# Gathering embedding rows by 128 instead of 104, with fewer of them ahead of the first scores

## The chip, the cores and the metric

The kernel runs on the 8 cores of one Trainium2 chip, each with its own 256 of the 2048 samples and no talk between cores. The metric is the device time of one execution in microseconds, that of the slowest core. Cores 0 to 3 are one die, cores 4 to 7 the other.

## The reference

A click-rate model. Per sample there are 13 dense numbers and 26 table indices, which give 39 fields of E = 64 numbers.

```python
dense_part = dense_input[:, :, None] * dense_embed[None]
sparse_part = sparse_embed[jnp.arange(N_SPARSE)[None, :], sparse_input]
all_input = jnp.concatenate([dense_part, sparse_part], axis=1).reshape(b, -1)
linear_out = all_input @ lin_w.T + lin_b
dnn_out = _dnn(all_input, ...) @ dnn_out_w.T + dnn_out_b      # 2496-1024-512-256
att = all_input.reshape(b, -1, E)
for i in range(3):                                            # 8 heads of 8
    q, v = att @ wq[i].T, att @ wv[i].T                       # by head
    attn = softmax(q @ q^T / sqrt(8))                         # 39 x 39 by head
    att = relu(attn @ v + att @ wr[i].T)
att_out = _dnn(att.reshape(b, -1), ...) @ att_dnn_out_w.T + att_dnn_out_b
return sigmoid(linear_out + dnn_out + att_out)
```

Everything is float32. The change touches only how `sparse_part` gets to the core: 26 x 1250 rows of 64 numbers lie in one table, and each sample needs 26 of them.

## The kernel before

Each core first does the attention (`attention_stage`), then the two dense nets (`dense_stage`). The 256 samples are cut in two halves of 128, and these into 11 chunks: a chunk is 12 samples of each half (24 in all; the last one has fewer). The two halves stand on partitions 0 to 63 and 64 to 127, with a field's 64 numbers down the partitions. A unit of work is one chunk in one layer; 33 units follow one another, layer by layer. The scores of a unit are worked on in banks (one PSUM bank takes 3 parts of a unit, 172 banks in all, 5.3 a unit), and all engines go through the same list of banks `b`, each in its own hand-written order:

- TensorE, two banks a step: scores (L535), the shift of the previous two banks by their maxima (L544, after the diagonal matrix of the maxima is made), the mix of values for older banks (L571), and then at set steps `pe_values` (L293), `pe_project` (L287) and, in the first layer, `pe_turn` (L278) for the chunk that comes two units later. Chunk c is turned at the end of step 0 for c = 2, and of steps 4, 10, 16, 20, 26, 32, 36 and 42 for c = 3 to 10; chunks 0 and 1 are turned before the first scores.
- VectorE: the maximum of each bank (L642), the diagonal (L332) for even banks below `DIAG_ON_POOL`, the low parts of x (L318), transposes and sums.
- ScalarE: the exponential (L697), spreads of values (L353), the take of a turned chunk (L299), high parts (L312), copies of the projection (L345) and the issue of the write of the queries to memory (L247).
- GpSimd: the gathers (L236), the diagonal (L332) for odd banks and for all from `DIAG_ON_POOL` on, and the norm (L365).
- The queue of SyncE reads the queries back (L256, L260), copies each chunk of x for the dense nets (L115, L117) and moves the mixed values (L271).

A gather is one indirect DMA issued by GpSimd (`gather_one`): up to 128 row numbers, one a partition, fetch that many rows of 64 numbers. Before the change, a gather takes 4 samples x 26 fields = 104 rows, one half of the chunk goes to `xt[..][:, g, 0, :]` and the other to `[:, g, 1, :]`, and a chunk takes 3 x 2 = 6 gathers. TensorE then turns the chunk with three transposes of 104 x 128, each of which gives 104 columns with both halves on their partitions, and ScalarE takes the 312 columns into x. `xt` has four buffers, so a chunk's first gather from chunk 4 on waits until the chunk four before is turned. GpSimd issues `EARLY` = 24 gathers (four chunks) in a row before it looks at the first bank, and after that one gather a bank, behind the bank's diagonal, in banks 0 to 41. `DIAG_ON_POOL` is 42, just behind them.

## Time and profile before

| | us |
|---|---|
| median of 3 runs | 605.56 (605.38 to 606.49) |
| the profiled execution | 605.18 |
| its span on core 7, the slowest | 602.9 |
| spans of the other cores | 580.8 to 600.9 |
| TensorE busy on core 7 | 493.1 (82%) |
| VectorE busy | 393.4 (65%) |
| ScalarE busy | 355.9 (59%) |
| GpSimd busy | 264.0 (44%), of which gathers 69.9 in 66 |

The profile is of core 7. A row of a timeline gives the start in us from the span's start, the duration in us (of the whole merged group, where the row ends with a count over 1), the engine, the line of the kernel, the operation, what it writes and reads, and in brackets how long the engine had been idle before it and what the profile takes for the releaser. PE is TensorE, DVE is VectorE, ACT is ScalarE, POOL is GpSimd. The duration of a gather on GpSimd is that of issuing it, not of the rows' arrival. A row of busy times gives the stretch and its length, then the busy us (and the number of instructions) of TensorE's matmuls, its weight loads, VectorE, ScalarE and GpSimd, the mean granted clock of TensorE as a share of 2.4 GHz, the busy share of the DMA engines and what they moved in GB/s.

### The profile page before, as it was taken

What the parts mean: (1) busy time and instruction counts of PE and PEld (TensorE: products, weight loads), DVE (VectorE), ACT (ScalarE), POOL (GpSimd) and SP (SyncE); (2) the same over time, 40 slices, a digit from 0 to 9 for tenths busy, and PEclk for the clock granted to TensorE, in tenths of its full rate; (3) what the DMA queues carried; (4) which work ended last, traced back from release to release, by engine and by line L of the source; (5) the groups of instructions that cost most, each with busy time, mean ns of one, the idle gap of its engine ahead of it and who ended that gap; (6) DMA issues with size and microseconds to landing.
All of it is one profiled execution on the core that took longest, in us unless ns stands there. A gap on an engine that the chain in (4) does not pass through costs nothing. (4 is left out here: it accounts for less than half of the span.)

```text
span 602.9 us, 16930 instructions; the slowest of 8 cores (580.8 to 602.9 us)
## 1 busy us (share of the span) xinstructions
PE 493.1 (82%) x6955; PEld 434.7 (72%) x6955; DVE 393.4 (65%) x536; ACT 355.9 (59%) x594; POOL 264.0 (44%) x254
## 2 busy tenths in 40 slices
PE   0228877768797999989999999994688998999996
PEld 0227766657576878777877888883687997799995
DVE  4415587587575887858797777765968968444430
ACT  2225546565565687867887878764943449344443
POOL 5835776676554666666666666664000000000000
PEclk9998999998987999999999999997699999899999
DMA  6415546556443445574444453530089688394000
GB/s 121 77 41 116 119 97 142 117 111 142 100 112 90 107 106 123 165 188 114 100 110 109 111 113 99 115 84 19 0 275 321 196 175 284 108 330 173 1 1 0
DMA packets 89839, 74.02 MB, mean 123 GB/s; under 512 B 63175, under 2 KB 80200, under 8 KB 87522
## 3 DMA queue, kind: packets, MB, share of 16 engines
q1 hardware_dynamic: 79682, 62.79, 40.5%
q10 hardware_dynamic: 7968, 8.39, 4.9%
q0 software_dynamic: 2112, 1.77, 1.9%
q8 instruction: 54, 0.88, 0.6%
q14 instruction: 23, 0.19, 0.1%
HBM read 47.91 MB, written 8.07 MB: 93 GB/s over the span
## 5 line engine op out<-in xcount | busy, mean ns | idle before, releaser
L332 POOL TENSOR_TENSOR m_diag<-m,minus_diag 117x468 fp32r<-117x468 f32 x151 | 161.4, 1078 | 129.4 <-DVE m L642 129.2
L535 PE MATMUL psS<-q_heads,q_bd 128*117 128x156 f32 x1032 | 177.3, 308 | 13.7 <-ACT e_sb L697 7.6
L535 PEld LDWEIGHTS psS<-q_heads,q_bd 128*117 128x117 f32 x1032 | 156.0, 186 | 23.6 <-ACT e_sb L697 10.8
L642 DVE TENSOR_REDUCE m<-psS 117x12 f32<-117x468 f32 x172 | 106.3, 624 | 64.2 <-PE psS L535 53.7
L960 PE MATMUL ps<-xT,w_part 128*128 128x256 f32 x960 | 125.5, 291 | 17.6 <-DVE w_part L887 15.4
L960 PEld LDWEIGHTS ps<-xT,w_part 128*128 128x128 f32 x960 | 120.0, 196 | 23.3 <-DVE w_part L887 16.3
L697 ACT ACTIVATE e_sb<-psS 117x468 f32<-117x468 f32 x172 | 91.5, 563 | 51.5 <-PE psS L544 28.4
L544 PE MATMUL psS<-m_diag,ones_block 117*117 117x468 f32 x172 | 83.7, 486 | 13.3 <-POOL m_diag L332 12.7
L236 POOL DMA_INDIRECT xt<-in_table,rows x66 | 69.9, 1060 | 20.0 <-issue 15.7
L353 ACT ACTIVATE v_sb<-psP,is_sample 117x512 f32<-117x512 f32 x99 | 60.8, 685 | 28.1 <-PE psP L293 19.4
L883 ACT ACTIVATE w_part<-w_ring 128x1280 fp32r<-128x1280 f32 x32 | 40.6, 1270 | 61.3 <-PE ps L960 54.1
L887 DVE TENSOR_TENSOR w_part<-w_ring,w_part 128x1280 fp32r<-128x1280 f32 x32 | 47.7, 1490 | 44.2 <-ACT w_part L883 44.0
L571 PEld LDWEIGHTS psO<-e_sb,v_sb 117*32 117x32 f32 x4128 | 48.5, 110 | 34.1 <-issue 31.6
L571 PE MATMUL psO<-e_sb,v_sb 117*32 117x39 f32 x4128 | 61.2, 203 | 10.6 <-issue 10.4
L318 DVE TENSOR_TENSOR x_part<-x,x_part 64x468 fp32r<-64x468 f32 x66 | 45.1, 684 | 34.5 <-ACT x_part L312 32.5
L287 PE MATMUL psP<-x_part,wqr_part 128*128 128x468 f32 x132 | 39.7, 426 | 28.9 <-DVE x_part L318 25.1
L345 ACT ACTIVATE qr<-psP 128x468 f32<-128x468 f32 x66 | 33.7, 563 | 32.7 <-PE psP L287 29.0
L375 DVE TENSOR_TENSOR o_dense<-o_dense,qr 64x936 f32<-64x936 f32 x33 | 49.7, 1506 | 2.4 <-DMA o_dense<-o_back 1.4
L287 PEld LDWEIGHTS psP<-x_part,wqr_part 128*128 128x128 f32 x132 | 24.2, 204 | 33.8 <-DVE x_part L318 26.1
L380 ACT ACTIVATE x<-o_dense 64x468 f32<-64x468 f32 x66 | 39.6, 600 | 14.7 <-DVE o_dense L375 14.2
L365 POOL TENSOR_TENSOR o_normed<-o_turned,recips 128x480 f32<-128x480 f32 x33 | 36.1, 1095 | 26.1 <-DVE recips L362 25.9
L544 PEld LDWEIGHTS psS<-m_diag,ones_block 117*117 117x117 f32 x172 | 31.6, 184 | 20.1 <-POOL m_diag L332 19.6
(61 smaller groups left out, 408.0 us busy)
## 6 DMA issues: line engine op xcount, KB each, us to landing
q_heads<-q_rows SPq DMA_DIRECT2D x132, 78.0 KB
w_ring<-in_dnn_w SPq DMA_DIRECT2D x8, 1280.0 KB, 12.4
w_ring<-in_att_w SPq DMA_DIRECT2D x8, 1280.0 KB, 14.6
q_rows<-qr ACTq DMA_DIRECT2D x66, 117.0 KB
q_bd<-q_rows SPq DMA_DIRECT2D x99, 78.0 KB
o_dense<-o_back SPq DMA_DIRECT2D x186, 39.0 KB
w_ring<-x SPq DMA_DIRECT2D x19, 117.0 KB
wide<-x SPq DMA_DIRECT2D x19, 117.0 KB
```

The lines of the kernel that those rows point to most:

```text
L236: nc.gpsimd.indirect_dma_start(out=xt[c % XT_RING][:, g, half, :], out_offset=None, in_=a["table"], in_offset=bass.IndirectOffsetOnAxis(ap ...
L287: last = nc.tensor.matmul(psP[:, half, 0:XN], wqr_part[:, part, layer * P:(layer + 1) * P], x_part[:, half, :], start=(part == HI), stop=( ...
L332: engine.tensor_tensor(m_diag[:, b % RING], m[:, b % RING, :].unsqueeze(2).to_broadcast([T, HEADS, F]), minus_diag[0:T, :].unsqueeze(1).to ...
L353: nc.scalar.activation(dst, src, ACT.Copy, scale=is_sample[0:T, k:k + 1]).then_inc(v_spread, 1)
L375: nc.vector.tensor_tensor(flat(mixed), o_dense[E:P].rearrange("p s x -> p (s x)"), flat(qr[u % QR_RING][E:P]), ALU.add).then_inc(res_added, 1)
L535: last = nc.tensor.matmul(psS[0:T, b % RING, j * HC:(j + 1) * HC], q_bd[u % Q_RING][:, hf, g].rearrange("p s f -> p (s f)"), q_heads[u % Q ...
L544: nc.tensor.matmul(psS[0:T, b % RING, 0:HALF * HC], ones_block[0:T, 0:T], m_diag[:, b % RING].rearrange("p h f -> p (h f)"), start=False, ...
L571: last = nc.tensor.matmul(psO[32 * q:32 * q + 32, hf, g * F:(g + 1) * F], v_sb[:, u % V_RING, g % G4 * 2 + g // G4, hf * QUADS + q, :], e_ ...
L642: nc.vector.tensor_reduce(m[:, b % RING, :], psS[0:T, b % RING, 0:HALF * HC].rearrange("p (h f) -> p h f", h=HEADS), AX_X, ALU.max).then_i ...
L697: nc.scalar.activation(e_sb[:, k % E_RING].rearrange("p h f -> p (h f)"), psS[0:T, k % RING, 0:HALF * HC], ACT.Exp, scale=SCALE) \
L887: nc.vector.tensor_tensor(w_part[:, i % 2, LO, 0:chunks(i)], raw_piece(i), w_part[:, i % 2, HI, 0:chunks(i)].bitcast(F32), ALU.subtract).t ...
L960: last = nc.tensor.matmul(ps[:, tile % 4, 0:B], w_part[0:k, i % 2, wp, c - j * KH, :], xT[0:k, xp, c, :], start=(c == 0 and m == 0), stop= ...
```

## The change

- A gather takes up to 128 rows. The 12 samples x 26 fields of a half are 312 rows: two gathers of 128 for each half, and one gather for what is left of both, 56 rows of the first half on partitions 0 to 55 and 56 of the second on 64 to 119 (the other partitions fetch row 0, which nothing reads). So `GATHERS` is 5 a chunk, 55 in all. The host lays the indices and the tables' starting rows out by partition and gather (`by_gather`).
- The turn of a chunk is two transposes of 128 x 128, and for the fifth gather two ordinary float32 products with columns of the identity, one for each half of the output's partitions, 56 columns each.
- The start of each field's table is now another number in each of the five columns, so the last of the five steps on the indices adds it by a tensor operation.
- GpSimd issues ten gathers (chunks 0 and 1), waits until chunk 1 is turned (`x_turned` at 2), issues the five of chunk 2, and then goes on one a bank, in banks 0 to 39. `EARLY` is 15, and `DIAG_ON_POOL` 40, by which the diagonal of bank 40 goes from VectorE to GpSimd.

```diff
@@ -33,9 +33,7 @@
...
 CHUNK = GROUPS * PACK
-TURN_SAMPLES = 4
-TURNS_X = CHUNK // 2 // TURN_SAMPLES
-GATHERS = 2 * TURNS_X
+GATHERS = 5
 W_SLOTS = 4
...
@@ -69,7 +67,7 @@
...
     B = out.shape[0]
-    ND, NS = a["embed"].shape[1], a["sparse"].shape[0] // TURN_SAMPLES
+    ND, NS = a["embed"].shape[1], a["minus_diag"].shape[1] - a["embed"].shape[1]
     F = ND + NS
...
@@ -118,12 +116,16 @@
...
 def attention_stage(nc, keep, sem, a, filled, ident, lin_w, w_ring, w0_in, x_pair, x_paired):
-    ND, NS = a["embed"].shape[1], a["sparse"].shape[0] // TURN_SAMPLES
+    ND, NS = a["embed"].shape[1], a["minus_diag"].shape[1] - a["embed"].shape[1]
     ROWS = a["table"].shape[0] // NS
...
 
-    T, TS = PACK * F, TURN_SAMPLES * NS
+    T = PACK * F
+    XR = CHUNK // 2 * NS
+    FULL = XR // P
+    REST = XR - FULL * P
+    assert GATHERS == 2 * FULL + 1 and REST <= E
     HF = GROUPS * F
...
@@ -140,7 +142,7 @@
...
     A, B = 0, 1
-    EARLY, DIAG_ON_POOL = 24, 42
+    EARLY, DIAG_ON_POOL = 3 * GATHERS, 40
     q_dram = nc.dram_tensor("q_rows", (Q_RING, QUADS * D, LANES, HALVES, HF), F32, kind="Internal").ap()
...
@@ -156,11 +158,11 @@
...
 
-        idx_in = sb("idx_in", [TS, CHUNKS * GATHERS], I32)
-        idx_f = sb("idx_f", [TS, CHUNKS * GATHERS])
-        wrap = sb("wrap", [TS, CHUNKS * GATHERS])
-        rows = sb("rows", [TS, CHUNKS * GATHERS], I32)
-        base = sb("table_base", [TS, 1])
+        idx_in = sb("idx_in", [P, CHUNKS * GATHERS], I32)
+        idx_f = sb("idx_f", [P, CHUNKS * GATHERS])
+        wrap = sb("wrap", [P, CHUNKS * GATHERS])
+        rows = sb("rows", [P, CHUNKS * GATHERS], I32)
+        base = sb("table_base", [P, GATHERS])
         dense = w_ring[:, 2:4].rearrange("p s n -> p (s n)")[:, 0:CHUNKS * G4 * PACK * ND] \
...
@@ -177,7 +179,7 @@
...
         v_sb = sb("v_sb", [T, V_RING, GROUPS, H, 32])
-        xt = [sb(f"xt{s}", [TS, TURNS_X, 2, E]) for s in range(XT_RING)]
+        xt = [sb(f"xt{s}", [P, GATHERS, E]) for s in range(XT_RING)]
         q_bd = [sb(f"q_bd{s}", [P, HALVES, GROUPS, PACK, F]) for s in range(Q_RING)]
...
@@ -229,12 +231,12 @@
...
 
-            c, g, half = n // GATHERS, n % GATHERS // 2, n % 2
+            c = n // GATHERS
             if n % GATHERS == 0 and c >= XT_RING:
...
             nc.gpsimd.indirect_dma_start(
-                out=xt[c % XT_RING][:, g, half, :], out_offset=None, in_=a["table"],
+                out=xt[c % XT_RING][:, n % GATHERS, :], out_offset=None, in_=a["table"],
                 in_offset=bass.IndirectOffsetOnAxis(ap=rows[:, n:n + 1], axis=0)).then_inc(gathered[c % XT_RING], 16)
...
@@ -274,10 +276,12 @@
...
 
-            for g in range(TURNS_X):
-                last = nc.tensor.transpose(psP[:, B, g * TS:(g + 1) * TS],
-                                           xt[c % XT_RING][:, g, :, :].rearrange("p b e -> p (b e)"),
-                                           ident[0:TS, 0:TS])
+            for g in range(FULL):
+                nc.tensor.transpose(psP[:, B, g * P:(g + 1) * P],
+                                    xt[c % XT_RING][:, 2 * g:2 * g + 2, :].rearrange("p b e -> p (b e)"), ident[:])
+            for half in range(2):
+                last = nc.tensor.matmul(psP[E * half:E * half + E, B, FULL * P:XR], xt[c % XT_RING][:, 2 * FULL, :],
+                                        ident[:, E * half:E * half + REST], start=True, stop=True)
             last.then_inc(x_turned, 1)
...
@@ -297,7 +301,7 @@
...
             nc.scalar.activation(x[u % X_RING].rearrange("p g s f -> p (g s) f")[:, :, ND:F],
-                                 psP[:, B, 0:TURNS_X * TS].rearrange("p (n f) -> p n f", f=NS), ACT.Copy).then_inc(x_taken, 1)
+                                 psP[:, B, 0:XR].rearrange("p (n f) -> p n f", f=NS), ACT.Copy).then_inc(x_taken, 1)
 
...
@@ -612,7 +616,10 @@
...
                 dve.wait_ge(idx_step, 4)
-                nc.vector.tensor_scalar(rows[:], wrap[:], base[:, 0:1], None, ALU.add).then_inc(idx_step, 1)
+                nc.vector.tensor_tensor(rows[:].rearrange("p (c g) -> p c g", g=GATHERS),
+                                        wrap[:].rearrange("p (c g) -> p c g", g=GATHERS),
+                                        base[:].unsqueeze(1).to_broadcast([P, CHUNKS, GATHERS]), ALU.add) \
+                  .then_inc(idx_step, 1)
 
...
@@ -665,6 +672,9 @@
...
                 for n in range(EARLY):
+                    if n == 2 * GATHERS:
+
+                        pool.wait_ge(x_turned, 2)
                     gather_one(pool, n)
...
@@ -1086,6 +1096,18 @@
...
 
+def by_gather(rows):
+
+    full = rows.shape[-1] // P
+    rest = rows.shape[-1] - full * P
+    out = np.zeros((P,) + rows.shape[1:-1] + (GATHERS,), dtype=rows.dtype)
+    for half in range(2):
+        for g in range(full):
+            out[..., 2 * g + half] = np.moveaxis(rows[half, ..., g * P:(g + 1) * P], -1, 0)
+        out[E * half:E * half + rest, ..., 2 * full] = np.moveaxis(rows[half, ..., full * P:], -1, 0)
+    return out
+
+
 def lay_out(inputs):
...
@@ -1098,7 +1120,7 @@
...
         "lin_w": by_f(g["lin_w"]).reshape(-1, P).T, "lin_b": g["lin_b"],
-        "table_base": np.tile(np.arange(NS, dtype=np.float32) * ROWS, TURN_SAMPLES)[:, None],
+        "table_base": by_gather(np.tile(np.arange(NS, dtype=np.float32) * ROWS, (2, CHUNK // 2))),
     }
...
@@ -1124,9 +1146,9 @@
...
             mine[name] = np.pad(rows, ((0, 0), (0, slots - share // 2), (0, 0)))
-        turned = mine["r_sparse_input"].reshape(2, chunks, TURNS_X, TURN_SAMPLES, NS)
+        sparse = by_gather(mine["r_sparse_input"].reshape(2, chunks, CHUNK // 2 * NS))
         own.append({"dense": c(mine["r_dense_input"].reshape(2, -1)),
-                    "sparse": c(turned.transpose(3, 4, 1, 2, 0).reshape(TURN_SAMPLES * NS, -1))})
+                    "sparse": c(sparse.reshape(P, -1))})
     return {k: c(v) for k, v in a.items()}, own
...
```

## Rows read from the trace of the kernel before

**Rows 1.** Spans and granted clock of the cores and dies.

```profile
core 7: 602.9 us, clock 0.969
die 0 (median of its cores): 583.9 us, clock 0.967
die 1 (median of its cores): 600.9 us, clock 0.963
```

**Rows 2.** Timeline of ScalarE on core 7, start of the attention.

```profile
29.04 1.84 ACT L353 ACTIVATE v_sb<-psP,is_sample 117x512 f32<-117x512 f32 x3 [8.26 <-remote]
38.25 0.44 ACT L299 ACTIVATE x<-psP 128x312 f32<-128x312 f32 x1 [7.37 <-remote]
...
50.80 1.01 ACT L697 ACTIVATE e_sb<-psS 117x468 f32<-117x468 f32 x2
```

**Rows 3.** Timeline of ScalarE on core 0, the same operations.

```profile
23.86 1.84 ACT L353 ACTIVATE v_sb<-psP,is_sample 117x512 f32<-117x512 f32 x3 [2.15 <-PE psP L293]
25.59 0.45 ACT L299 ACTIVATE x<-psP 128x312 f32<-128x312 f32 x1
...
39.58 1.14 ACT L697 ACTIVATE e_sb<-psS 117x468 f32<-117x468 f32 x2
```

**Rows 4.** TensorE timeline, core 7: turns of chunks 0, 1 and 2.

```profile
13.89 0.75 PE L278 MATMUL psP<-ident,xt 104*128 104x104 f32 x3 [13.89 <-DMA xt<-in_table,rows]
...
22.68 0.73 PE L278 MATMUL psP<-ident,xt 104*128 104x104 f32 x3
...
47.13 0.43 PE L278 MATMUL psP<-ident,xt 104*128 104x104 f32 x3
```

**Rows 5.** Timeline of GpSimd on core 7: gathers 6 and 24, first diagonal.

```profile
11.23 0.98 POOL L236 DMA_INDIRECT xt<-in_table,rows  x1 [0.27 <-issue]
...
35.57 0.98 POOL L236 DMA_INDIRECT xt<-in_table,rows  x1 [0.27 <-issue]
47.16 0.97 POOL L332 TENSOR_TENSOR m_diag<-m,minus_diag 117x468 fp32r<-117x468 f32 x1 [10.60 <-DVE m L642]
```

**Rows 6.** Timeline of ScalarE on core 7 around its first take.

```profile
12.56 1.47 ACT L687 ACTIVATE v_sb<-sum_columns 117x1536 f32<-117x1536 f32 x1
14.68 0.44 ACT L299 ACTIVATE x<-psP 128x312 f32<-128x312 f32 x1 [0.66 <-issue]
```

**Rows 7.** Timeline, core 7: last gathers and turns of chunks 9 and 10.

```profile
137.92 1.02 POOL L236 DMA_INDIRECT xt<-in_table,rows  x1 [0.18 <-issue]
...
141.54 0.46 PE L278 MATMUL psP<-ident,xt 104*128 104x104 f32 x3 [0.42 <-DMA xt<-in_table,rows]
...
153.49 1.02 POOL L236 DMA_INDIRECT xt<-in_table,rows  x1 [0.18 <-issue]
...
157.65 0.46 PE L278 MATMUL psP<-ident,xt 104*128 104x104 f32 x3 [1.27 <-DMA xt<-in_table,rows]
```

**Rows 8.** Busy time of the engines on core 7 in the first layer.

```profile
55.00:160.00 105.00, 82.64 (x1364) 70.28 (x1362) 69.96 (x100) 61.08 (x113) 71.05 (x67) 0.98 0.51 114
```

**Rows 9.** Timeline of GpSimd, core 7: gathers in banks 4, 9 and 19.

```profile
55.18 0.98 POOL L236 DMA_INDIRECT xt<-in_table,rows  x1 [0.27 <-issue]
...
67.18 1.02 POOL L236 DMA_INDIRECT xt<-in_table,rows  x1 [0.18 <-issue]
...
94.87 1.02 POOL L236 DMA_INDIRECT xt<-in_table,rows  x1 [0.19 <-issue]
```

**Rows 10.** Timeline of TensorE, core 7: turns of chunks 3, 4 and 6.

```profile
57.49 0.49 PE L278 MATMUL psP<-ident,xt 104*128 104x104 f32 x3
...
70.70 1.13 PE L293 MATMUL psP<-wv,x 128*117 128x128 f32 x8
71.67 0.43 PE L278 MATMUL psP<-ident,xt 104*128 104x104 f32 x3
71.94 0.99 PE L535 MATMUL psS<-q_heads,q_bd 128*117 128x156 f32 x6
...
98.02 0.49 PE L278 MATMUL psP<-ident,xt 104*128 104x104 f32 x3
```

## The prediction

> **What bounds the kernel now.** I read the spans of the cores first. The slowest core sets the time: core 7, and its whole die ends 17.0 us after the other (600.9 against 583.9) at nearly the same TensorE clock [rows 1]. So what happens on cores 4 to 7 decides, and a gain on the first die alone is worth nothing. The profiled execution took 605.18 us, 2.3 us more than the span of core 7 (602.9), and lies 0.4 us under the median of 605.56; the sum below is made against 605.18.
>
> Next I laid ScalarE's start on core 7 beside that on core 0 [rows 2, 3]. Core 0 spreads the values after an idle time of 2.15 us and takes the second chunk at once. Core 7 is idle 8.26 us ahead of the same spread and 7.37 us ahead of the take, both put down to "remote", that is to no event that this core's records hold. The matmul whose result the take needs ended at 23.4 [rows 4], so neither idle time is the wait for data. Together they are 8.26 - 2.15 + 7.37 = 13.5 us, and the first exponential of a score comes at 50.80 on core 7 against 39.58 on core 0: 11.2 us, where the dies end 17.0 apart. The first of these late starts falls while GpSimd issues its early gathers, the second begins there and ends 1.7 us behind their last [rows 2, 5]. That is a coincidence in time, not yet a cause, since core 0 has the same gathers and no such wait.
>
> Then I looked at what the gathers themselves hold up. At the start TensorE turns chunk 0 at 13.89, after the sixth gather [rows 4, 5]. Chunk 2 is turned only at 47.13, long after its gathers. Later, in the first layer, TensorE is busy 82.6 of 105 us, GpSimd 71.1 and VectorE 70.0 [rows 8]: no engine is full, and TensorE is the nearest to it. It waits twice for a gather: 0.42 us for chunk 9 and 1.27 us for chunk 10 [rows 7].
>
> **The change part by part.** *First chunk.* Five gathers instead of six end one slot sooner: 0.98 + 0.27 = 1.25 us [rows 5], if a gather of 128 rows takes as long as one of 104. Were its time in proportion to its rows, each would be 0.98 x 128 / 104 = 1.21 us, and the five would end 0.1 us sooner only. The nearest row is the 0.98 us; I take it plus a little, 1.05. The turn in front of ScalarE gets longer, 0.73 to about 1.3 us, as it runs at the start, where products also take longer than later. ScalarE is itself busy until 12.56 + 1.47 = 14.03 and takes at 14.68 [rows 6], so at most 0.65 us can be had. Taken: -0.3 us, bounds -0.65 and +0.8.
>
> The Trainium skill (DMA: Bandwidth & Descriptors, Anatomy of one DMA) says that generating descriptors is small and that many can be emitted before the cost grows. By that rule the 1.05 would be 0.98 and this term -0.5.
>
> *The wait behind the tenth gather.* GpSimd alone waits; behind it are the five gathers of chunk 2 and then its diagonals. The second turn ends at 23.4 [rows 4], five slots of 1.25 to 1.48 us end at 29.7 to 30.9, and with 3.1 us for landing (below) chunk 2 is there by 34. It is wanted at 47.13: cover of 13 us, cost nothing. If the late starts of ScalarE vanished, the cover would be gone: with the 11.2 us of rows 2 and 3 taken off, it is wanted at about 36, still behind 34. GpSimd is free 5 to 6 us sooner than the 36.55 of today, but its first diagonal starts after 10.60 us of idling for VectorE's maxima [rows 5], so on this core that is worth nothing.
>
> *The later gathers, one a bank.* How long does a gather take to land? The two that TensorE waited for ended on GpSimd at 138.94 and 154.51, and TensorE began at 141.54 and 157.65 [rows 7]: 2.6 and 3.1 us. The first chunk took 13.89 - 12.21 = 1.7 us [rows 4, 5]. In the new order chunk c's last gather goes out in bank 5(c-3)+4. For chunk 3 that is the slot which ends at 56.16 [rows 9], lands at 58.8 to 59.3, and is wanted at 57.49 [rows 10]: 1.3 to 1.8 us of wait (0.4 with 1.7 us to land). For chunk 4 it is the slot ending at 68.20, landing by 71.3, wanted at 71.67: none. For chunk 6 it ends at 95.89, lands at 98.5 to 99.0, wanted at 98.02: 0.5 to 1.0. The others have three banks or more, or a turn some 5 us off. Added: 2.3 us. Removed: the waits of chunks 9 and 10, whose gathers now end two banks sooner, 1.7 us. Net +0.6, bounds -1.3 and +1.1.
>
> *The turn on TensorE.* Today three transposes of 104 columns hold it 0.27 us (71.67 to 71.94), and four products of 128 columns 0.97 us, 0.24 each [rows 10]. The new turn has two transposes of 128 columns, 2 x 0.09 x 128 / 104 = 0.22 us, and two full float32 products of 56 columns: between 0.24 x 56 / 128 = 0.11 and 0.24 us each. Sum 0.44 to 0.70, or 0.17 to 0.43 more, and for the nine turns from chunk 2 on 1.5 to 3.9 us. TensorE is busy 79% of the layer [rows 8]; I put 80% of the middle on the path: +2.1, bounds 0 (hidden in its idle time) and +3.9.
>
> The Trainium skill (TensorE: Matmul & The Clock Gate, Terms) has the transpose mode as four times faster for float32, which speaks against making a third of the turn by products. By that rule 56 columns cost 0.09 x 56 / 104 x 4 = 0.19 us each, the turn 0.60 us, and the term +2.4. The rows of the values' product agree in kind: 0.24 us against 0.11 for 128 columns.
>
> *Longer gathers* stand ahead of diagonals on GpSimd in banks 0 to 39, 0 to 0.23 us each. The count a bank is unchanged, and GpSimd has 32% of idle time there. +0.2, bounds 0 and +2. The diagonal of bank 40 goes to GpSimd, one operation of 0.97 us against 2 gathers of 1.25 us each that leave banks 40 and 41: nothing. Loads of indices, the five steps on them and the take are as long as now: nothing.
>
> *The late starts.* If the 13.5 us have to do with the gathers in flight, fewer of them give something. A gather adds 16 to its semaphore whatever its rows, so the early ones fall from 24 x 16 = 384 counts to 240. This is not shown by any row. Bounds: 0, and the 11.2 us by which core 7 starts late. In proportion to the counts it would be 13.5 x 144 / 384 = 5.1 us; I take half, -2.6, as only some of what reaches the core then comes from gathers.
>
> Sum: 605.2 - 0.3 + 0.6 + 2.1 + 0.2 - 2.6 = 605.2, and, as that is the profiled run's own time, near no change. The slowest of four nearly equal cores moves less than one of them; I forecast 605.0.
>
> **The rivals.** *A: the late starts go.* Without them the slower die starts like the other, up to 11.2 us sooner, and everything behind starts with it. With the 2.6 us of rows-based cost (0.6 + 2.1 + 0.2 - 0.3) this gives 605.2 - 11.2 + 2.6 = 596.6 us; if one of the two goes, about 600.5. For it: both fall into the early gathers, and none this long comes later on that core. Against: the first die has the same gathers. *B: chunks 3 and 6 land behind their turn, and the turn is longer,* the slower side. The place is TensorE's queue, where the turn stands ahead of the next scores. It decides from a landing of over 1.3 us, as chunk 3's gather ends 1.3 us ahead of its turn. Its price is 1.8 + 1.0 for the waits, 3.9 for products that cost as much as those of 128 columns, less the 1.7 removed; with nothing from the late starts that is 605.2 + 5.0 - 0.3 + 0.2 = 610.1, and with the middle turn 608.3. *C: the gather costs by its rows.* Then 55 of them take as long as 66 did, 55 x 1.48 = 81 us against 66 x 1.25 = 83, the relief is nil, chunk 0 is late by 0.8, and the time 605.2 + 0.8 + 0.6 + 2.1 + 0.9 = 609.6 without the gain; with half of it 607.
>
> **How the numbers follow.** Forecast case (603 to 606.8, its own range) 0.43, of which 0.12 is over 0.2% faster and 0.31 within. A 0.27, all faster. B 0.20 and C 0.10, nearly all slower. A measurement of this kernel can tell about 0.2%, 1.2 us, from no change. Faster 0.39, same 0.33, slower 0.28. The range must take most of A and of B: 596 to 609.
>
> **What would show it.** Right: chunk 0 turned at about 13 us with five gathers; the turn holding TensorE 0.5 to 0.6 us; a wait for a gather at chunk 3 and none at 9 and 10; GpSimd free by 31; the die with cores 4 to 7 still last, with idle times of ScalarE of 6 us or more put down to "remote" near 25 to 40 us. Wrong: those idle times gone (A), a turn of 0.7 us with waits at chunks 3 and 6 (B), gathers of 1.2 us (C), or the two dies ending together.

## The result and the profile after

| | before | after |
|---|---|---|
| median, run beside each other on one chip, us | 606.25 (13 runs, 604.0 to 614.9) | 602.53 (13 runs, 598.6 to 604.4) |
| ratio | | 0.9936 [0.9915, 0.9957] |
| the profiled execution, us | 605.18 | 598.56 |
| median span of cores 0 to 3 / 4 to 7 in it | 583.9 / 600.9 | 588.5 / 596.0 |
| first exponential of a score, cores 0 to 3 | 38.5 to 40.2 | 37.8 to 39.0 |
| first exponential of a score, cores 4 to 7 | 44.7, 47.0, 46.1, 50.8 | 38.6, 38.0, 38.1, 39.0 |

Some executions of any kernel here run slower, with one die at a lower clock; ratios and, in the tables of the experiments, times and spans leave these out. The kernel is 0.64% faster. The execution profiled is its fastest, 4.0 us under its median. In it the dies, which ended 17.0 us apart, end 7.5 apart, and from both sides: cores 4 to 7 are 4.9 us sooner and cores 0 to 3 are 4.6 us later. These are the lines of the cores and dies that answer to [rows 1]:

```profile
core 6: 596.7 us, clock 0.957
core 7: 595.8 us, clock 0.953
die 0 (median of its cores): 588.5 us, clock 0.966
die 1 (median of its cores): 596.0 us, clock 0.956
```

ScalarE's timeline on core 7, which answers to [rows 2]:

```profile
22.64 1.84 ACT L357 ACTIVATE v_sb<-psP,is_sample 117x512 f32<-117x512 f32 x3 [2.15 <-PE psP L297]
24.37 0.45 ACT L303 ACTIVATE x<-psP 128x312 f32<-128x312 f32 x1
...
38.98 1.01 ACT L707 ACTIVATE e_sb<-psS 117x468 f32<-117x468 f32 x2
```

Both late starts are gone. The spread now waits 2.15 us for TensorE, exactly as on core 0 before [rows 3], and the take follows at once. The first exponential comes at 38.98 where it came at 50.80.

GpSimd on the same core, in answer to [rows 5]. The first row is the gather behind the new wait:

```profile
23.71 1.27 POOL L238 DMA_INDIRECT xt<-in_table,rows  x1 [7.13 <-PE psP L283]
25.25 0.94 POOL L238 DMA_INDIRECT xt<-in_table,rows  x1 [0.27 <-issue]
...
30.28 0.94 POOL L238 DMA_INDIRECT xt<-in_table,rows  x1 [0.27 <-issue]
35.10 0.97 POOL L336 TENSOR_TENSOR m_diag<-m,minus_diag 117x468 fp32r<-117x468 f32 x1 [3.88 <-DVE m L649]
```

A gather of 128 rows is issued in 0.94 us, a slot of 1.21 against 1.25 for 104 rows. GpSimd waits 7.13 us ahead of the eleventh gather, is done at 31.2 (with the five of chunk 2 and the first of bank 0, which follows them at once), and still idles 3.88 us ahead of its first diagonal for VectorE's maximum: the wait is covered.

TensorE on core 7, in answer to [rows 4, 10]: the turn of chunk 0, that of chunk 2 and what follows it, and that of chunk 3.

```profile
13.30 0.66 PE L280 MATMUL psP<-ident,xt 128*128 128x128 f32 x2 [13.30 <-DMA xt<-in_table,rows]
13.89 0.47 PE L283 MATMUL psP<-ident,xt 128*64 128x56 f32 x4
...
35.31 0.38 PE L280 MATMUL psP<-ident,xt 128*128 128x128 f32 x2
35.62 0.33 PE L283 MATMUL psP<-ident,xt 128*64 128x56 f32 x4
35.88 1.05 PE L539 MATMUL psS<-q_heads,q_bd 128*117 128x156 f32 x6
...
47.19 0.41 PE L280 MATMUL psP<-ident,xt 128*128 128x128 f32 x2 [1.49 <-DMA xt<-in_table,rows]
```

The turn of chunk 2 holds TensorE from 35.31 to 35.88, 0.57 us against 0.27. Chunk 3 waits 1.49 us for its last gather, and no later turn on this core waits for one. On the other cores chunk 3 waits 0.58 to 2.29 us. Chunk 6 waits 0.36 on core 4 and 0.58 on core 5, but 0.86 to 2.09 on cores 0 to 3, where chunk 4 waits too on three of the four (0.59 to 1.96).

So the first layer begins 6.1 to 11.8 us sooner on cores 4 to 7 (8.7 in the mean). How much is left of it further on? The starts of the 58th exponential (a third of the attention, about the first layer) and of the 172nd (the last), as cores 4, 5, 6, 7:

| exponential | before, us | after, us | mean gain |
|---|---|---|---|
| 1st | 44.7 47.0 46.1 50.8 | 38.6 38.0 38.1 39.0 | 8.7 |
| 58th | 192.1 197.0 193.2 198.0 | 187.3 188.5 185.2 189.5 | 7.4 |
| 172nd | 405.2 411.8 410.0 413.4 | 402.9 405.3 404.0 406.6 | 5.4 |

Only 1.3 us of the gain is lost within the first layer, where the longer turns are. Another 2.0 us go between the 58th and the 172nd, where the change touches nothing. That stretch takes a single core anything from 213 to 225 us in the traces of this case, the kernel before included, so one execution each doesn't say whether the change has a part in it.

And why do the two dies still end apart? From the 1st to the 58th exponential the cores of the slower one took 147.9 us in the mean before, against 139.3 on the other, and take 149.2 against 140.2 now. That difference of 8.6 to 9.1 us is half of the 17.0 before, and the change leaves it. In this stretch the slower die shows gaps in the middle of the mix of values, which are put down to nothing. TensorE on core 7 near 74 us:

```profile
73.14 0.61 PE L575 MATMUL psO<-e_sb,v_sb 117*32 117x39 f32 x42
74.22 0.25 PE L575 MATMUL psO<-e_sb,v_sb 117*32 117x39 f32 x3 [0.47 <-issue]
74.97 0.26 PE L575 MATMUL psO<-e_sb,v_sb 117*32 117x39 f32 x4 [0.51 <-issue]
75.71 0.79 PE L575 MATMUL psO<-e_sb,v_sb 117*32 117x39 f32 x31 [0.48 <-issue]
```

Core 7 has 17 such gaps of about 0.5 us, cores 4 to 7 have 16 to 21 each, cores 0 to 3 have none. The last one is at 129 to 136 us, the last gather at 139 to 143. Before there were 21 to 24 a core, the last at 149 to 155, with the last gather at 149 to 155 too.

### The profile page after: what moved, and what is told of

The parts are those of the page before. It is cut to its first block and busy times, and to the rows that moved or that the text cites. A ratio compares the mean times of both kernels' runs of the same rounds, so it can differ in the third digit from the quotient of the medians.

```text
span 596.7 us, 16985 instructions; the slowest of 8 cores (584.7 to 596.7 us)
## 1 busy us (share of the span) xinstructions
PE 503.4 (84%) x6988; PEld 442.1 (74%) x6988; DVE 390.9 (66%) x535; ACT 356.2 (60%) x594; POOL 253.1 (42%) x244
## 5 line engine op out<-in xcount | busy, mean ns | idle before, releaser
L336 POOL TENSOR_TENSOR m_diag<-m,minus_diag 117x468 fp32r<-117x468 f32 x152 | 163.5, 1085 | 127.6 <-DVE m L649 127.4
L539 PE MATMUL psS<-q_heads,q_bd 128*117 128x156 f32 x1032 | 180.4, 312 | 15.8 <-ACT e_sb L707 8.8
L539 PEld LDWEIGHTS psS<-q_heads,q_bd 128*117 128x117 f32 x1032 | 158.9, 189 | 26.8 <-ACT e_sb L707 12.5
L970 PE MATMUL ps<-xT,w_part 128*128 128x256 f32 x960 | 128.2, 295 | 16.9 <-DVE w_part L897 14.6
L970 PEld LDWEIGHTS ps<-xT,w_part 128*128 128x128 f32 x960 | 122.9, 200 | 22.4 <-DVE w_part L897 15.3
L897 DVE TENSOR_TENSOR w_part<-w_ring,w_part 128x1280 fp32r<-128x1280 f32 x32 | 47.7, 1491 | 47.1 <-ACT w_part L893 46.8
L238 POOL DMA_INDIRECT xt<-in_table,rows x55 | 57.0, 1036 | 23.5 <-issue 12.1
L379 DVE TENSOR_TENSOR o_dense<-o_dense,qr 64x936 f32<-64x936 f32 x33 | 48.0, 1456 | 1.6 <-DMA o_dense<-o_back 0.6
L384 ACT ACTIVATE x<-o_dense 64x468 f32<-64x468 f32 x66 | 39.6, 600 | 15.5 <-DVE o_dense L379 15.1
L316 ACT ACTIVATE x_part<-x 64x468 fp32r<-64x468 f32 x66 | 39.0, 591 | 3.3 <-PE psP L291 1.7
```

Source lines behind the costliest of these rows:

```text
L238: nc.gpsimd.indirect_dma_start(out=xt[c % XT_RING][:, n % GATHERS, :], out_offset=None, in_=a["table"], in_offset=bass.IndirectOffsetOnAxi ...
L336: engine.tensor_tensor(m_diag[:, b % RING], m[:, b % RING, :].unsqueeze(2).to_broadcast([T, HEADS, F]), minus_diag[0:T, :].unsqueeze(1).to ...
L379: nc.vector.tensor_tensor(flat(mixed), o_dense[E:P].rearrange("p s x -> p (s x)"), flat(qr[u % QR_RING][E:P]), ALU.add).then_inc(res_added, 1)
L539: last = nc.tensor.matmul(psS[0:T, b % RING, j * HC:(j + 1) * HC], q_bd[u % Q_RING][:, hf, g].rearrange("p s f -> p (s f)"), q_heads[u % Q ...
L897: nc.vector.tensor_tensor(w_part[:, i % 2, LO, 0:chunks(i)], raw_piece(i), w_part[:, i % 2, HI, 0:chunks(i)].bitcast(F32), ALU.subtract).t ...
L970: last = nc.tensor.matmul(ps[:, tile % 4, 0:B], w_part[0:k, i % 2, wp, c - j * KH, :], xT[0:k, xp, c, :], start=(c == 0 and m == 0), stop= ...
```

## The experiments

**Two theories.** *Q (queue):* what holds up ScalarE and VectorE of one die is a long row of gathers issued one behind another. A row of 15 or more does it, rows of 10 and 5 don't (to every count of early gathers the one of bank 0 comes on top, which is issued right behind them), and later every single gather still does it a little (the gaps in the mix). *T (the rest of the change):* the late starts are chance, or belong to the form of the gathers, or to how many are issued before the first scores, and the gain is something else. (The expectations for chip B call the wait alone theory W and the number alone theory G.) The experiments ran on three chips, B, C and D, each row beside the kernel before on the same chip. A is the chip of the result; the record doesn't say whether it is one of them. On B the held-up die is that of cores 4 to 7, on C and D that of cores 0 to 3; so it isn't a property of certain core numbers. "Span" below is the middle of a die's four cores, its median over the runs compared.

| chip | kernel | time, us | ratio | held-up die | other die |
|---|---|---|---|---|---|
| B | before | 609.99 | | 604.5 | 588.5 |
| B | before_wait | 610.96 | 1.0018 [0.9978, 1.0058] | 605.2 | 590.8 |
| B | after_no_wait | 604.72 | 0.9922 [0.9887, 0.9956] | 599.2 | 591.7 |
| B | after_20_no_wait | 606.69 | 0.9947 [0.9910, 0.9984] | 599.1 | 589.1 |
| C | before | 609.74 | | 603.6 | 585.2 |
| C | after_again | 601.83 | 0.9867 [0.9819, 0.9915] | 597.2 | 590.0 |
| C | after_wait_20 | 605.09 | 0.9940 [0.9894, 0.9986] | 600.4 | 587.3 |
| C | after_no_late | 586.47 | 0.9626 [0.9585, 0.9667] | 580.9 | 579.0 |
| C | after_no_products | 596.56 | 0.9791 [0.9745, 0.9837] | 592.4 | 584.7 |
| D | before | 607.25 | | 603.1 | 585.4 |
| D | after_third | 600.72 | 0.9899 [0.9869, 0.9928] | 595.3 | 587.5 |
| D | after_no_wait_again | 603.74 | 0.9945 [0.9918, 0.9971] | 599.2 | 589.4 |
| D | after_16_rows | 598.51 | 0.9857 [0.9816, 0.9898] | 595.9 | 585.0 |
| D | after_one_product | 600.64 | 0.9882 [0.9847, 0.9918] | 595.1 | 584.9 |

The changed kernel itself gains 0.64% on A, 1.33% on C and 1.01% on D, so what a row is worth is read on one chip only.

### Chip B: is it chance, the wait, or the number of gathers?

**before_again:** the kernel before, unchanged.

> The kernel before, once more, for a second trace of its start. If the late starts on cores 4 to 7 belong to this kernel, ScalarE or VectorE is idle again for 6 us or more between 22 and 42 us on these four cores and the first exponential comes at 44 to 51 us there, against 38 to 40 us on cores 0 to 3. If they are chance, some of the four cores start like cores 0 to 3. Time 604 to 607 us.

Its first exponential comes at 44.7, 47.2, 47.2 and 47.0 on cores 4 to 7, and at 38.8 to 41.1 on cores 0 to 3. The late starts belong to the kernel. The time isn't in the 604 to 607 us expected: the median of this kernel on B is 609.99. ScalarE on core 6, and the end of GpSimd's row of gathers on it:

```profile
31.73 1.03 ACTq L247 DMA_DIRECT2D q_rows<-qr  x2
43.75 1.84 ACT L353 ACTIVATE v_sb<-psP,is_sample 117x512 f32<-117x512 f32 x3 [12.05 <-remote]
```

```profile
37.54 0.98 POOL L236 DMA_INDIRECT xt<-in_table,rows  x1 [0.30 <-issue]
38.63 0.98 POOL L332 TENSOR_TENSOR m_diag<-m,minus_diag 117x468 fp32r<-117x468 f32 x1
```

On this core the spread for chunk 1 was on time, and it is that for chunk 2 which starts late, after 12.05 us of idle time where core 0 has 4.90, and 5.2 us behind the end of the row of gathers (38.52). Which operation is caught differs from core to core, and TensorE can be caught too: on core 5, here and in the first trace, it stands idle for about 11 us ahead of a projection (L287). All four cores of the die are caught both times.

**before_wait:** the wait alone, in the kernel before.

```diff
                 for n in range(EARLY):
+                    if n == 2 * GATHERS:
+                        pool.wait_ge(x_turned, 2)
                     gather_one(pool, n)
```

> The kernel before with the wait alone: 12 gathers of 104 rows (chunks 0 and 1), the wait for chunk 1 to be turned, then 12 more. Theory W, the wait is what removes the late starts: first exponential at 38 to 41 us on all cores, and a time 2 to 4 us under that of before. Theory G, fewer gathers in flight over the whole start remove them (24 stay 24): late starts as before, first exponential at 44 us or later on cores 4 to 7, time 605 to 607.

Nothing gained: the ratio is 1.0018, and the first exponential at 47.5 to 49.5 on cores 4 to 7. ScalarE and GpSimd on core 5:

```profile
22.85 1.84 ACT L353 ACTIVATE v_sb<-psP,is_sample 117x512 f32<-117x512 f32 x3 [2.15 <-PE psP L293]
...
46.06 1.84 ACT L353 ACTIVATE v_sb<-psP,is_sample 117x512 f32<-117x512 f32 x3 [15.39 <-remote]
```

```profile
18.73 0.98 POOL L236 DMA_INDIRECT xt<-in_table,rows  x1 [0.27 <-issue]
23.63 1.59 POOL L236 DMA_INDIRECT xt<-in_table,rows  x1 [3.92 <-PE psP L278]
...
39.36 0.98 POOL L236 DMA_INDIRECT xt<-in_table,rows  x1 [0.27 <-issue]
```

Behind the first row of twelve the spread at 22.85 is on time. The next one, during the second row of twelve (23.63 to 40.34, with bank 0's), comes after 15.39 us of idle time (5.46 on core 0) and 5.7 us behind that row. The wait only moves the hold-up behind itself.

**after_no_wait:** the kernel after, without the wait, so 15 gathers in one row. **after_20_no_wait:** the same with 20.

```diff
                 for n in range(EARLY):
-                    if n == 2 * GATHERS:
-
-                        pool.wait_ge(x_turned, 2)
                     gather_one(pool, n)
```

```diff
-    EARLY, DIAG_ON_POOL = 3 * GATHERS, 40
+    EARLY, DIAG_ON_POOL = 4 * GATHERS, 40
```

> The changed kernel without the wait: 15 gathers of 128 rows in a row, ended at about 22.7 us. Theory W: the late starts come back at least in part, first exponential past 42 us on some of cores 4 to 7, time 1 to 3 us over that of the changed kernel. Theory G, the number is what counts: first exponential at 38 to 40 us on all cores, time as the changed kernel's, 599 to 604.

> The changed kernel with 20 gathers at once (four chunks, as before) and no wait, then one a bank in banks 0 to 34. The row of gathers lasts until about 28.8 us. Both theories have late starts here: first exponential at 43 us or later on cores 4 to 7, time 604 to 607. If the shape of the gathers (128 rows, 5 a chunk) and the products in the turn were all that matters, it starts at 38 to 40 us and takes 600 to 603, less about 1 us as chunk 3 no longer comes late.

With 15 the first exponential comes at 39.9 to 43.3 on cores 4 to 7, with 20 at 42.7 to 47.7. The same line of ScalarE on core 7, first of after_no_wait, then of after_20_no_wait:

```profile
29.08 1.84 ACT L357 ACTIVATE v_sb<-psP,is_sample 117x512 f32<-117x512 f32 x3 [8.90 <-remote]
```

```profile
32.89 1.84 ACT L357 ACTIVATE v_sb<-psP,is_sample 117x512 f32<-117x512 f32 x3 [12.15 <-remote]
```

Five gathers more, 6 us of GpSimd, move the end of the idle time by 3.8 us. Over the four cores it ends at 27.3 to 29.1 with 15, and at 29.6 to 33.3 with 20. This is a dose and its effect, which neither chance nor the form of the gathers gives, as both kernels have the new form. It would also fit a rule by the mere number before the first scores; against that stand 15 with the wait (38.0 to 39.3) and without it.

In the whole time the two are not told apart (0.9922 and 0.9947, with intervals that overlap). The traces show one reason. With 20 early gathers five fewer fall into the first layer. From the 1st to the 58th exponential the held-up die's cores take 145.6 us in the mean there and 144.7 in after_wait_20 below, against 148.9 to 149.2 in the three traces of the changed kernel. So a part of what a late start costs comes back in the first layer.

### Chip C: is it the whole early phase, and what do the later gathers and the products cost?

**after_again:** the kernel after, unchanged, as the measure for this chip.

> The changed kernel once more, on the chip of the following kernels. Theory Q: on cores 4 to 7 the engines are held up while, and for about 6 us after, a long row of gathers runs; rows of ten and five are short enough. Then the first exponential is at 38 to 40 us on all cores again and the time is 0.5 to 0.8% under that of before. If the even start of the one trace was chance, it is 42 us or more on some core, with an idle time of over 5 us put down to remote or issue.

The ratio is 0.9867, the first exponential at 38.2 to 39.3 on all eight cores. Against before the held-up die is 6.4 us sooner (603.6 to 597.2) and the other one 4.8 later (585.2 to 590.0).

**after_wait_20:** ten, the wait, and then ten more in place of five.

```diff
-    EARLY, DIAG_ON_POOL = 3 * GATHERS, 40
+    EARLY, DIAG_ON_POOL = 4 * GATHERS, 40
```

> The changed kernel with ten gathers behind the wait instead of five (chunks 2 and 3), then one a bank in banks 0 to 34. It takes away the late arrival of chunk 3. Theory Q: the second row lasts from 23.7 to about 36 us, and the engines of cores 4 to 7 are held up until 40 to 42: first exponential at 41 to 45 us there, time 1 to 4 us over the changed kernel's. Rival: only what is issued ahead of the second turn counts; then it starts at 38 to 40 us everywhere and is 0.5 to 1.5 us faster than the changed kernel, as TensorE no longer waits for chunk 3.

The first exponential falls back to 43.9 to 46.1 on cores 0 to 3 and stays at 37.8 to 39.1 on cores 4 to 7. The time rises by 3.3 us (601.83 to 605.09; the intervals of the two ratios just overlap). ScalarE and GpSimd on core 1:

```profile
42.64 1.84 ACT L357 ACTIVATE v_sb<-psP,is_sample 117x512 f32<-117x512 f32 x3 [11.72 <-remote]
```

```profile
24.18 1.25 POOL L238 DMA_INDIRECT xt<-in_table,rows  x1 [6.16 <-PE psP L283]
...
36.90 0.94 POOL L238 DMA_INDIRECT xt<-in_table,rows  x1 [0.27 <-issue]
```

A first row of ten holds nobody up, a second row of ten does. So it isn't the length of a row alone that decides; what runs beside it counts too. That only five follow the wait is as much a part of the gain as the wait itself.

**after_no_late:** the 40 later gathers are left out, and chunks 3 to 10 are turned from the rows of chunks 0 to 2, so that all other work stays.

```diff
-                                    xt[c % XT_RING][:, 2 * g:2 * g + 2, :].rearrange("p b e -> p (b e)"), ident[:])
+                                    xt[c % 3][:, 2 * g:2 * g + 2, :].rearrange("p b e -> p (b e)"), ident[:])
...
-                        pe.wait_ge(gathered[c % XT_RING], GATHER * (c // XT_RING + 1))
+                        if c < 3:
+                            pe.wait_ge(gathered[c], GATHER)
...
-                late = list(range(EARLY, CHUNKS * GATHERS))
+                late = []
```

> The changed kernel without the 40 gathers of banks 0 to 39: chunks 3 to 10 are turned from the rows of chunks 0 to 2, so the output is not the reference's. Theory Q: in the first layer too the cores 4 to 7 are held up by gathers. Then TensorE's gaps of 0.5 us inside the mix (14 to 18 on each of these cores, none on cores 0 to 3) vanish, the first layer (first to 58th exponential) takes 133 to 138 us on all cores instead of 144 to 150 on cores 4 to 7, both dies end together, and the time falls by 10 to 16 us. Rival: the copies of x and the queries' traffic hold these cores up; then the gaps stay, cores 4 to 7 are still some 8 us behind, and only GpSimd's share is gained, 2 to 5 us on all cores.

The output isn't the reference's. The time falls by 15.4 us (601.83 to 586.47), and the dies end together:

```profile
die 0 (median of its cores): 579.1 us, clock 0.968
die 1 (median of its cores): 579.7 us, clock 0.965
```

TensorE's waits on core 2 from 40 to 190 us, first of after_again, then of after_no_late (total us, times, longest):

```profile
PE psS L548 <- POOL m_diag L336: 7.0, 5, 2.6
PE psO L575 <- issue: 7.0, 16, 0.5
PE psP L291 <- DVE x_part L322: 5.6, 4, 2.0
...
PE psP L280 <- DMA xt<-in_table,rows: 2.6, 2, 1.7
```

```profile
PE psS L548 <- POOL m_diag L336: 12.3, 8, 2.9
PE psP L291 <- DVE x_part L322: 5.1, 3, 2.0
```

The 16 gaps in the mix are gone with the gathers. By the spans, the other die, which has no gaps, loses 11.0 us (590.0 to 579.0), and the held-up die 16.3 (597.2 to 580.9), so 5.3 us more are its own. The stages of the profiled executions say where. Each figure is the mean of a die's four cores in us, held-up die / other die:

| stage | after_again | after_no_late | after_no_products |
|---|---|---|---|
| to the 1st exponential | 38.7 / 38.7 | 39.5 / 38.8 | 38.5 / 38.6 |
| 1st to 58th | 148.9 / 141.0 | 134.2 / 135.2 | 146.9 / 138.6 |
| 58th to 172nd | 217.0 / 220.5 | 218.5 / 219.9 | 218.9 / 217.0 |
| 172nd to the end | 192.6 / 190.4 | 187.1 / 186.4 | 188.9 / 189.5 |

In the first layer, where the 40 gathers are, the other die gains 5.8 us and the held-up die 14.7. That is 8.9 us of its own, as much as the gaps on its cores sum up to (7.0 to 9.0 us in after_again), and with it the two dies take the same time there. The 5.8 us include TensorE's waits for rows to land, 2.6 to 5.5 us on the cores of the other die. A further 3.9 and 5.4 us fall behind the last exponential, where neither kernel gathers. What gives them isn't shown.

**after_no_products:** the two products of the turn are left out for chunks 2 to 10.

```diff
-                nc.tensor.transpose(psP[:, B, g * P:(g + 1) * P],
+                last = nc.tensor.transpose(psP[:, B, g * P:(g + 1) * P],
...
-            for half in range(2):
+            for half in range(2 if c < 2 else 0):
```

> The changed kernel without the two float32 products in the turns of chunks 2 to 10, so that 56 of 312 columns of these chunks hold old values and the output is not the reference's. The turn holds TensorE 0.57 us in the changed kernel and 0.27 us in the one before. If it lies on the path as the prediction took it, leaving out some 0.35 us nine times gains 2 to 3 us; if TensorE's idle time in the first layer covers it, under 1 us.

The output isn't the reference's. The time falls by 5.3 us (601.83 to 596.56), on both dies alike (4.8 and 5.3). A turn and what follows it, on TensorE of core 6:

```profile
35.11 0.38 PE L280 MATMUL psP<-ident,xt 128*128 128x128 f32 x2
35.33 0.96 PE L539 MATMUL psS<-q_heads,q_bd 128*117 128x156 f32 x6
```

Without the products the turn holds TensorE 0.22 us, where with them it holds it 0.57. So they cost 0.35 us a turn, 3.2 us for nine. In the first layer, where they all are, the traces are shorter by 2.0 and 2.4 us (the table above). The other 3 us of the 5.3 fall behind the first layer, unevenly, where no turn runs: they aren't shown to be the price of the turn, and the two intervals touch (0.9819 to 0.9915 against 0.9745 to 0.9837).

### Chip D: the wait once more, rows against number, one product

**after_third:** the kernel after, unchanged. **after_no_wait_again:** the same edit as after_no_wait.

> The changed kernel again, as the measure for the three beside it on this chip. On the die that is held up the first exponential comes at 38 to 40 us as on the other, and TensorE has 13 to 17 gaps of 0.5 us in the mix on each of its cores. Time 0.5 to 1.3% under that of before.

> The changed kernel without the wait, beside the changed kernel itself. Theory Q: 15 gathers in a row hold three or four cores of one die up by 2 to 4 us ahead of the first exponential, and the time is 2 to 4 us over the changed kernel's. Rival: the wait is worth nothing, as the first layer takes back what the start gives; then the two are within 1.2 us.

The wait is worth 3.0 us here (600.72 against 603.74), 3.9 of it on the held-up die and 1.9 on the other. The intervals overlap at their ends (to 0.9928, from 0.9918), so its size too is rough, and the 1.9 us of a die that isn't held up are no late start. The traces agree in direction: on core 0 the first exponential comes at 38.6 with the wait and at 40.8 without, on core 3 at 38.0 and 40.5.

**after_16_rows:** each of the 40 later gathers fetches 16 rows and not 128. The chunks use three buffers in turn instead of four, so that all other rows are those of chunks 0 to 2; the turns read them so too.

```diff
-            if n % GATHERS == 0 and c >= XT_RING:
+            if n % GATHERS == 0 and c >= 3:
...
-                pool.wait_ge(x_turned, c - XT_RING + 1)
+                pool.wait_ge(x_turned, c - 2)
...
-                out=xt[c % XT_RING][:, n % GATHERS, :], out_offset=None, in_=a["table"],
+                out=xt[c % 3][0:P if n < EARLY else 16, n % GATHERS, :], out_offset=None, in_=a["table"],
-                in_offset=bass.IndirectOffsetOnAxis(ap=rows[:, n:n + 1], axis=0)).then_inc(gathered[c % XT_RING], 16)
+                in_offset=bass.IndirectOffsetOnAxis(ap=rows[0:P if n < EARLY else 16, n:n + 1], axis=0)).then_inc(gathered[c % XT_RING], 16)
```

> The changed kernel with the 40 later gathers cut to 16 rows each (the other rows keep those of chunks 0 to 2, so the output is not the reference's). The count of gathers stays, their rows fall to an eighth. If the cores of one die are held up by each gather as such, the gaps in the mix stay at 12 or more a core and the time is within 3 us of the changed kernel's. If by the rows or bytes moved, the gaps vanish as they did without the gathers, and the time falls by 8 us or more, less GpSimd's own share.

The output isn't the reference's. The held-up die takes 595.9 us against 595.3 with eight times the rows, and the gaps in the mix stay: 17, 15, 17 and 14 on cores 0 to 3 against 18, 19, 19 and 19, none on cores 4 to 7. GpSimd's timeline on core 2, of after_16_rows and then of after_third:

```profile
55.58 0.83 POOL L238 DMA_INDIRECT xt<-in_table,rows  x1 [0.30 <-issue]
```

```profile
56.73 0.94 POOL L238 DMA_INDIRECT xt<-in_table,rows  x1 [0.30 <-issue]
```

An eighth of the rows takes 0.11 us less to issue. It is the number of gathers that costs, hardly their rows.

**after_one_product:** the first half of the fifth gather is turned by a transpose, the second by the product.

```diff
+            nc.tensor.transpose(psP[0:E, B, FULL * P:FULL * P + P], xt[c % XT_RING][:, 2 * FULL, :], ident[:])
...
-            for half in range(2):
-                last = nc.tensor.matmul(psP[E * half:E * half + E, B, FULL * P:XR], xt[c % XT_RING][:, 2 * FULL, :],
-                                        ident[:, E * half:E * half + REST], start=True, stop=True)
+            last = nc.tensor.matmul(psP[E:2 * E, B, FULL * P:XR], xt[c % XT_RING][:, 2 * FULL, :],
+                                    ident[:, E:E + REST], start=True, stop=True)
```

> The changed kernel with the first half of the fifth gather turned by a transpose of 128 columns (72 of them unused) instead of a product; the second half stays a product. Leaving out both products for nine chunks took 5.5 us off. One transpose in place of one product should take some 0.1 us off each turn and 0.5 to 1.5 us off the time; if the price of the turn lies in its products' weight loads and their number, up to 2.5 us.

600.64 against 600.72 us: no difference that this can tell, though the other die ends 2.6 us sooner. The edit didn't do what was expected of it. On TensorE of core 2 the turn got longer and not shorter, 0.67 us (35.30 to 35.97) instead of 0.57:

```profile
35.30 0.27 PE L279 MATMUL psP<-ident,xt 128*64 128x128 f32 x1
...
35.97 1.05 PE L539 MATMUL psS<-q_heads,q_bd 128*117 128x156 f32 x6
```

So this run doesn't test a shorter turn. No kernel that computes everything was clearly faster than the changed one.

## Why the prediction missed its likeliest case

The forecast was 605.0 us, near no change. Measured are 602.53 us, 3.7 under the kernel before on that chip. That lies in the range of 596 to 609 and 0.5 us below the 603 at which the forecast's own case ended. What happened is the mechanism of rival A, to which 0.27 was given: the late starts went. Its number, 596.6 us, wasn't reached.

- **The late starts (-2.6 us in the sum) is the step that failed.** I scaled the 13.5 us by the counts of semaphores to 5.1 and took half. Both late starts went completely on all four cores, worth 6.1 to 11.8 us at the first exponential, 8.7 in the mean. The scaling was wrong in kind: the hold-up doesn't shrink in proportion to the number of gathers up to the first scores. It is there with 15 or more in a row (first exponential 39.6 to 43.3, with 20 up to 47.7, with 24 up to 50.8) and not visible with 10 and 5. That the first die had the same gathers was the argument against rival A, and it did not carry.
- **The turn on TensorE (+2.1, bounds 0 and +3.9) was about right.** It holds TensorE 0.57 us as foretold, 0.30 more, so 2.7 for nine. How much of that is on the path the first layer of after_no_products tells: 3.2 us less of turns made it 2.0 and 2.4 us shorter, which is near the 80% that I took. That the whole time fell by 5.3 us there, over the upper bound, isn't explained.
- **Rival A's own number.** 596.6 us was 605.2 - 11.2 + 2.6. The 11.2 us is core 7, the latest of its die, against core 0. In the mean of their four cores the dies' first exponentials lay 7.6 us apart (47.14 and 39.56), and with that the sum is 600.2. On C and D the dies moved against each other by 6.4 + 4.8 = 11.2 and 7.8 + 2.1 = 9.9 us, which is the size of the 11.2, but more than late starts of 6.5 to 7.6 us in the two traces of the kernel before can give. Of the 8.7 us at the first exponential 7.4 were left at the 58th and 5.4 at the 172nd, and the other die, 1.1 us sooner at the first exponential, was 2.7 us later at the 172nd. What takes the rest behind the first layer no row shows. TensorE's granted clock from 150 to 190 us was 0.87 on all of cores 4 to 7, against 0.91 to 0.96 before; in other runs of either kernel it lies anywhere from 0.83 to 0.96, so this belongs to that execution and isn't shown to be the change's doing.
- **That the time came out within the range** owes something to chance: the late starts gave over three times the -2.6, and in the traces 3.0 us that stand in no term were lost behind the first layer (7.4 us of gain at the 58th exponential, 4.4 at the end, as means of cores 4 to 7).
- **The first chunk (-0.3, bounds -0.65 and +0.8) held.** Chunk 0 is turned from 13.30 (it was 13.89), and the take begins at 14.40 (14.68 before). The turn at the start lasts 1.1 us (13.30 to 14.36), where 1.3 was costed.
- **The wait behind the tenth gather (0) held.** GpSimd is through the five at 30.0 (29.7 to 30.9 foretold) and, with the gather of bank 0, at 31.2, and chunk 2 is turned at 35.31, where the cover was said to shrink to about 36 if the late starts went. The wait isn't free of effect, however: it is worth about 3 us by itself on D, 2.1 of them at the held-up die's first exponential, as it parts the row of 15.
- **Landing of the later gathers (+0.6 net) was nearly right on core 7.** Chunk 3 waits 1.49 us (1.3 to 1.8 foretold), chunks 9 and 10 no more. Chunk 6, for which 0.5 to 1.0 was foretold, waits 0.36 and 0.58 on two of the four cores and not on core 7. There that is 1.5 added and 1.7 removed: about nothing. Chunk 4, for which nothing was foretold, waits 0.59 to 1.96 us on three cores of the other die, and chunk 6 waits 0.86 to 2.09 on all four there.
- **Longer gathers (+0.2) and rival C are false.** A gather of 128 rows mostly takes 0.94 to 0.98 us where one of 104 mostly took 0.98 to 1.02. (The 0.9 us in rival C's sum is worked out from nothing.) The Trainium skill (DMA: Bandwidth & Descriptors, Anatomy of one DMA) says that many descriptors can be emitted before the cost grows; here the trace agrees, down to 0.83 us for 16 rows.
- **The clue in front of the sum was read right and then not followed.** What set the slower die apart at its start was 13.5 us of idle time on core 7 within the row of gathers. "A coincidence in time" deserved more weight than the rest of the sum, whose terms were each under 3 us. And it was not the only thing: the slower first layer (147.9 us against 139.3) made up the other half of the 17.0 us, and the prediction didn't look at it.
- The Trainium skill (TensorE: Matmul & The Clock Gate, Terms) has the transpose mode four times faster for float32. The rows come near to it: the two transposes alone hold TensorE 0.22 us for 256 columns, and the products add 0.35 for 112, a factor of 3.6 a column. The start times within a turn that has both (0.31 and 0.26 us on core 7) would give 1.9 and mislead, as the transposes' share then holds 0.09 us that is gone when the products are.

## What to carry to other kernels

When one die ends late at the same clock, lay its first 50 us beside the other die's, and look for idle time that is put down to no event; what an engine that seems off the path issues in that stretch is the first suspect. Break a long row of gathers into short ones, no longer than the next work needs, and prefer fewer gathers with all 128 rows to more with less: the cost goes by the gather. Price a late start by the mean over the die's cores and not by its latest core alone, and follow the gain stage by stage, as part of it can be lost where the change touches nothing. Price an instruction that is added in a chain by the start of what follows, with it and without it.

## What the runs showed of the hardware

On each of A to D one die (cores 4 to 7 on A and B, cores 0 to 3 on C and D) is held up by GpSimd's gathers, and the other shows next to none of it, with the same instructions. ScalarE, VectorE and at times TensorE there stand idle for up to 15 us within and behind a row of gathers, in the rows above until 1.7 us (core 7 before) to 5.7 us (core 5 of before_wait) behind its end. TensorE stops for some 0.5 us within a stream of matmuls, 11 to 26 times on each core of that die in the first layer, while gathers are issued, and not once there when the later gathers are left out. In the first layer the 40 later gathers cost 14.7 us on the held-up die and 5.8 on the other, one profiled execution of each kernel compared.

The first exponential on the held-up die, against how the early gathers are issued:

| early gathers | rows each | first exponential, us |
|---|---|---|
| 10, wait, 5 | 128 | 38.0 to 39.3 |
| 15 | 128 | 39.6 to 43.3 |
| 20 | 128 | 42.7 to 47.7 |
| 24 | 104 | 44.7 to 50.8 |
| 10, wait, 10 | 128 | 43.9 to 46.1 |
| 12, wait, 12 | 104 | 47.5 to 49.5 |

Which resource the gathers and the held-up engines share, and why only one die is touched, these runs don't settle. Open too is whether ten and five are the best split, as none shorter was tried.
